# Scan phase of a two-layer model: two decay buffers in place of three, and a new order of the work around them

## What was changed

- All decays go to the two PSUM buffers, by the parity of the step; the SBUF buffer is gone, and with it two waits on it.
- GpSimd makes the C products of steps 3, 5, 8 and 11 (before: 5, 8, 13 and 16).
- silu of z moves from step 11 to step 17 on ScalarE, with a load of the table for exp and ln behind it; at step 11 that load stays, behind the tanh.
- The last tile of z goes to bank 7 instead of 6, after the last graph-convolution tile has been copied out of it; ScalarE copies it at step 1 instead of 0, and the copy of the graph-convolution tile moves from step 1 to step 0.
- The copy of the low rows (dt, B, C) moves from the end of step 11 to step 12, behind the decays of step 14.
- The graph convolution's 22 matmuls all run in steps 16 to 23 (before: three of them in steps 0 and 1 of the next block).

```diff
-ON_POOL = (5, 8, 13, 16)
-SPARE = (13, 16)
-GCN_AT = {16: 4, 17: 1, 18: 4, 19: 2, 21: 2, 22: 3, 23: 3}
-GCN_TAIL = 19
+ON_POOL = (3, 5, 8, 11)
+GCN_AT = {16: 4, 17: 2, 18: 3, 19: 2, 20: 1, 21: 2, 22: 4, 23: 4}
...
 def decay_home(k):
-    return 4 if k in SPARE else 2 * (sum(n not in SPARE for n in range(k)) % 2)
+    return 2 * (k % 2)
...
 u_gp:
-                gp.wait_ge(scan.sem, scan.at(i - 1, SPARE[-1] + 1))
...
 transposes_c:
-            pe.wait_ge(z_kept.sem, z_kept.at(i - 1))
+            pe.wait_ge(z_kept.sem, z_kept.at(i - 1, 2))
...
 z_proj:
-                pe.wait_ge(z_kept.sem, z_kept.at(i, 2))
-            bank = (5, 6, 6)[f]
+                pe.wait_ge(gcn_kept.sem, gcn_kept.at(i - 1))
+                pe.wait_ge(sp_relu.sem, sp_relu.at(i))
+                pe.wait_ge(sp_abs.sem, sp_abs.at(i))
+            bank = 5 + f
...
 mamba_out, m == 0:
+                if more:
+                    pe.wait_ge(z_kept.sem, z_kept.at(i + 1))
...
 body_pe:
-                    if k == 0:
-                        gcn(pe, i - 1, 1 - j, GCN_TAIL, GCN_TAIL + 1)
-                    if k == 1:
-                        gcn(pe, i - 1, 1 - j, GCN_TAIL + 1, 2 * CPROD)
...
 decay:
-            if k == SPARE[0]:
-                for f in range(2):
-                    act.wait_ge(stored[f].sem, stored[f].at(i))
-            if k == SPARE[0] or before not in ON_POOL:
+            if before not in ON_POOL:
                 reset(act, k)
...
 body_act:
-                ahead = k + DA_AHEAD
-                if ahead < STEPS:
-                    if ahead not in SPARE:
-                        decay(act, i, ahead)
-                    if ahead + 1 in SPARE:
-                        decay(act, i, ahead + 1)
-                elif front:
-                    decay(act, i + 1, ahead - STEPS)
-                if k == 0:
+                for n in range(STEPS):
+                    if decay_before(n) == k:
+                        if n > k:
+                            decay(act, i, n)
+                        elif front:
+                            decay(act, i + 1, n)
+                if back and k == 0:
+                    gcn_act(act, i - 1, 1)
+                if k == 1:
                     z_act(act, i, 2)
...
-                if back and k == 1:
-                    gcn_act(act, i - 1, 1)
...
                 if k == 11:
                     if front:
                         xm_silu_act(act, i + 1, 1 - j)
-                    z_silu_act(act, i)
                     if back:
                         tanh_act(act, i - 1)
                     exp_ln_table(act)
-                    if front:
-                        low_act(act, i + 1)
+                if front and k == 12:
+                    low_act(act, i + 1)
+                if k == 17:
+                    z_silu_act(act, i)
+                    exp_ln_table(act)
```

More of the change, by code:

```diff
@@ L96, in decay_before @@
     return n
-assert (STEPS - len(SPARE)) % 2 == 0 and set(SPARE) <= set(ON_POOL)
 def nth(steps, name):
@@ L329, in build @@
         sp1 = front_rows[:, 0:DT3, :]
-        spare = front_rows[:, 4:6, :]
         u_row = lambda f: front_rows[:, (4, 5, 3)[f], :]
@@ L1274, in front_pe, with mamba_out @@
             z_proj(pe, i, j, 1)
-        def mamba_out(pe, i, j, m):
+        def mamba_out(pe, i, j, m, more=True):
             if m == 0:
+                if more:
+                    pe.wait_ge(z_kept.sem, z_kept.at(i + 1))
                 pe.wait_ge(yz.sem, yz.at(i))
@@ L1327, in body_pe @@
             for k in range(STEPS):
-                last_of_tile = k % (2 * GROUPS) == 2 * GROUPS - 1
+                last_of_tile = k in (7, 15)
                 if last_of_tile:
@@ L1409, in _ @@
             body_pe(pe, NB - 1, 1, front=False, front2=False)
-            gcn(pe, NB - 1, 1, GCN_TAIL, 2 * CPROD)
             for m in range(KT):
-                mamba_out(pe, NB - 1, 1, m)
+                mamba_out(pe, NB - 1, 1, m, False)
             for m in range(KT):
@@ L1511, in decay_buf @@
             b = decay_home(k)
-            return spare if k in SPARE else ps[:, b:b + 2, :]
+            return ps[:, b:b + 2, :]
         def reset(act, k):
@@ L1601, in z_act @@
             act.wait_ge(yz.sem, yz.at(i - 1, 1 if f < 2 else 2))
-            nc.scalar.activation(zs[:, f, :], ps[:, (5, 6, 6)[f], :], ACT.Copy).then_inc(z_kept.sem, 1)
+            nc.scalar.activation(zs[:, f, :], ps[:, 5 + f, :], ACT.Copy).then_inc(z_kept.sem, 1)
         def xm_silu_act(act, i, j):
```

## The computation

```python
xz = x @ m_in_w
xm, z = jnp.split(xz, 2, axis=-1)
xm = silu(causal_conv(xm) + m_conv_b)
dt, Bm, Cm = jnp.split(xm @ m_xproj_w, [DT_RANK, DT_RANK + D_STATE], axis=-1)
dt = softplus(dt @ m_dt_w + m_dt_b)
dA = jnp.exp(dt[..., None] * A)                  # the "decays"
dBx = dt[..., None] * Bm[:, :, None, :] * xm[..., None]
h = dAt * h + dBxt                               # one step of the scan over time
y = jnp.einsum('lbdn,bln->bld', hs, Cm)          # the "C products" and their sum over states
y = y + m_D * xm
y = y * silu(z)
x_mamba = y @ m_out_w
gate = sigmoid(x_gcn @ gate_gcn_w + ... + x_mamba @ gate_mamba_w + ...)
fused = gate * x_gcn + (1.0 - gate) * x_mamba
out = layernorm(fused @ out_w + out_b + residual)
```

## Where the time went without the edit

| | before |
|---|---|
| median of 3 runs | 3302.11 us (3300.88 to 3305.76) |
| the profiled execution | 3307.8 us, its span 3305.8 us |
| busy share: TensorE, VectorE, ScalarE, GpSimd | 84%, 56%, 47%, 59% |
| granted TensorE clock, mean | 0.889 |
| scan with decays in PSUM, 128x1024 | 2287 ns mean, x320 |
| C product on VectorE, 128x1024 | 1223 ns mean, x320 |
| B product on GpSimd, 128x1024 | 2467 ns mean, x336 |
| C product on GpSimd, 128x1024 | 2345 ns mean, x64 |
| one exponential of the decays, 128x255 | 459 ns mean, x1408 |

### One profiled run, no edit

The page is one execution under the profiler, slowest core; times in us unless marked ns, Lnnn a source line. Parts: engine busy times, 40 slices in busy tenths (PEclk is TensorE's granted clock), DMA queues, the critical chain, the costliest instruction groups (busy, mean ns, idle before and its releaser), DMA issues. The chain is left out here.

```text
span 3305.8 us, 48900 instructions
## 1 busy us (share of the span) xinstructions
PE 2786.7 (84%) x13980; PEld 1708.9 (52%) x13981; DVE 1842.2 (56%) x2959; ACT 1559.2 (47%) x3453; POOL 1962.9 (59%) x1095
## 2 busy tenths in 40 slices
PE   3679999966888888888888888888656599999998
PEld 3557777732232332333323323322245499999998
DVE  2322222316888888888888888889667511111111
ACT  1212233226667667676676666766433233333332
POOL 5401111107899998899889988899548533333333
PEclk9859999987988989988989889898855599999999
DMA  4310000003333322333323323223033477777675
GB/s 119 105 26 15 9 14 14 10 15 123 109 110 109 109 86 86 104 102 109 101 75 106 109 96 109 92 82 118 17 120 100 127 162 163 162 162 163 163 163 115
DMA packets 169122, 320.32 MB, mean 97 GB/s; under 512 B 27716, under 2 KB 108189, under 8 KB 168774
## 3 DMA queue, kind: packets, MB, share of 16 engines
q1 hardware_dynamic: 140230, 286.95, 28.7%
q0 software_dynamic: 28800, 32.40, 5.3%
HBM read 247.28 MB, written 59.49 MB: 93 GB/s over the span
## 5 line engine op out<-in xcount | busy, mean ns | idle before, releaser
L825 POOL TENSOR_TENSOR arena<-arena 128x1024 f32<-128x1024 f32 x336 | 823.0, 2467 | 23.3 <-DMA arena<-u_scratch 18.7
L1998 DVE TENSOR_TENSOR_SCAN ps<-ps,arena 128x1024 f32<-128x1024 f32 x320 | 731.9, 2287 | 166.7 <-ACT ps L1538 150.4
L1538 ACT ACTIVATE ps<-arena,nega 128x255 f32<-128x255 f32 x1408 | 581.9, 459 | 10.1 <-DVE arena L1998 7.4
L755 POOL DMA_INDIRECT out_dram<-arena x136 | 212.0, 1559 | 466.6 <-DMA out_dram<-arena 232.2
L1321 PE MATMUL ps<-arena,fold 128*32 128x256 f32 x3072 | 267.0, 428 | 195.2 <-DVE arena L2006 102.8
L2006 DVE TENSOR_TENSOR arena<-ps,arena 128x1024 f32<-128x1024 f32 x320 | 391.3, 1223 | 10.1
L1263 PE MATMUL ps<-arena,wconv 128*96 128x512 f32 (+1 forms) x704 | 390.2, 685 | 1.7 <-ACT arena L1627 1.7
L1007 PE MATMUL ps<-arena 96*128 96x128 f32 x3264 | 389.8, 276 | 0.0
L1007 PEld LDWEIGHTS ps<-arena 96*128 96x128 f32 x3264 | 385.6, 193 | 0.0
L1473 ACT ACTIVATE arena<-ps 128x768 f32<-128x768 f32 x136 | 110.3, 811 | 455.0 <-PE ps L1007 455.0
L1321 PEld LDWEIGHTS ps<-arena,fold 128*32 128x32 f32 x3072 | 64.9, 113 | 484.0 <-DVE arena L2006 240.5
(11 more groups left out here) (267 smaller groups left out, 4347.9 us busy)
## 6 DMA issues: line engine op xcount, KB each, us to landing
arena<-w_dram SPq DMA_DIRECT2D x136, 576.0 KB, 4.6
arena<-dt_scratch SPq DMA_DIRECT2D x96, 512.0 KB, 3.8
arena<-u_scratch SPq DMA_DIRECT2D x96, 512.0 KB, 5.1
arena<-bc_scratch SPq DMA_DIRECT2D x120, 256.0 KB, 3.7
arena<-slots_scratch SPq DMA_DIRECT2D x136, 97.0 KB, 3.3
dt_scratch<-arena SPq DMA_DIRECT2D x96, 128.0 KB
u_scratch<-arena SPq DMA_DIRECT2D x96, 128.0 KB
out_dram<-H SPq DMA_DIRECT2D x16, 384.0 KB, 2.6
```

Source lines behind the costliest of these rows:

```text
L755: gp.indirect_dma_start(out=out, out_offset=bass.IndirectOffsetOnAxis(ap=tok_s[j], axis=0), in_=ys[j], in_offset=None, compute_op=ALU.add) ...
L825: nc.gpsimd.tensor_tensor(quarters(hb[k % HRING]), quarters(ub[q % 2]), state_row(Bb[j][m], k), ALU.mult)\
L1538: last = nc.scalar.activation(quarter(buf, s)[:, 1:SEQ], quarter(dtb[q % 2], s)[:, 1:SEQ], ACT.Exp, scale=nega[:, c:c + 1])
L1998: V.tensor_tensor_scan(out=buf if k in ON_POOL else da, data0=da, data1=buf, initial=0.0, op0=ALU.mult, op1=ALU.add).then_inc(scan.sem, 1)
```

## Measured

Change in run time: -1.2%.

The kernel after takes 3265.19 us (3258.18 to 3268.95, 4 runs) against 3301.78 us (3300.88 to 3305.76, 4 runs) of the kernel before on the same chip: a ratio of 0.9884, 95% interval 0.9865 to 0.9904. It is faster by 37 us, about a third of the 105 us forecast. The profiled execution has a span of 3256.2 us.

What follows compares the result with a forecast made beforehand. VectorE was taken to set the pace in the scan phase. Gains of 8.5 us a block less 1.5 us gave 7 us x 15 blocks = 105 us, so 3197 us, range 3150 to 3262.

Steps and rivals of the forecast that it cites:

- The first wait: VectorE's 4.25 us wait for ScalarE's decay of step 3: copying z's last tile one decay later returns about 3.5 us.
- the premise that VectorE sets the pace: In the scan phase VectorE was taken to set the pace, one block of 512 tokens lasting 101.44 us.
- The second wait: VectorE's 4.30 us wait for decays at step 14: moving silu of z and the low-row copy away returns 2 us.
- The third wait: VectorE's 2.96 us wait for the output product: with step 16's product off GpSimd, TensorE reaches it earlier, 2 us back.
- The SBUF scans: Decays in PSUM instead of SBUF end a slowdown of GpSimd products beside such scans; VectorE gains about 1 us there.
- The deduction: 1.5 us off each block: GpSimd's lead shrinks in steps 3 to 11, TensorE waits on C products, small decay waits stay.
- The strongest way to a slower kernel: GpSimd's late product of step 11 holds x projection and ScalarE; VectorE stalls about 10 us: 3325 us; slower had chance 0.12.

Runs made afterwards that it cites:

- the fastest kernel: The kernel after, but with the C product of step 3 made by VectorE, so GpSimd makes three (5, 8, 11): 3204.6 us, ratio 0.9694 to the kernel before.

## Afterwards

### Why the prediction was wrong

**The main cause of the measured outcome.** Two parts pull against each other. Taking the third decay buffer out of SBUF is what makes the kernel faster: with the buffer and GpSimd's products left as before (steps 5, 8, 13 and 16), all the rest of the change gives a ratio of 0.9957 to the kernel before, and the same with all decays in PSUM gives 0.9722 (3210.6 us). Moving the products to steps 3, 5, 8 and 11 then takes about two thirds of that back, to 0.9884 (3265.2 us), and all of it is the product of step 3: with that one made by VectorE instead, the kernel took 3204.6 us. GpSimd is in the middle of three B products when the scan of step 3 ends, and begins this product 3.1 us late. TensorE stands up to 4.15 us at the sum of step 3, runs the next eight convolution matmuls at a lower clock (5.0 to 6.0 us and not 3.7 in 9 of 12 blocks), and hands ScalarE the mamba output product late; ScalarE's decays of step 8 stand behind that copy, and VectorE waits for them (5.17 us in the block read, 3.69 us on average). Made only 2.3 us earlier in GpSimd's own list, the product brought back 44 us.

**The sum against the blocks.** The forecast was 8.5 us won and 1.5 us lost in each block. Measured were 2.1 us won up to step 3 (forecast 3.5), 1.8 us in steps 10 to 14 (forecast 2) and 3.5 us in steps 14 to 19 (forecast 3, as 2 for the output product and 1 for the scans in SBUF), and 4.6 us lost in steps 3 to 10 (forecast 1.5): 2.8 us in place of 7.

**The first wait, 3.5 us expected back at step 3.** Right in mechanism, too large in size. ScalarE no longer waits for the GpSimd product in front of its copy of z, but VectorE's wait shrank only from 4.25 to 1.95 us on average, since the normalisation now waited itself, 2.41 us in the block read, for GpSimd's layernorm tail of another block. The scan of step 3 starts 2.1 us earlier in the block. What the forecast did not ask is whether time won there is kept. Between steps 3 and 9 TensorE has no wait above 0.2 us in the kernel before and none in the fastest kernel, so the premise that VectorE sets the pace does not hold there. In the fastest kernel 1.6 of the 2.2 us won at step 3 are left at step 10; with the buffer and the products as before step 3 came 3.7 us earlier, and only 1.8 us were left. Winning time ahead of a stretch is of full use only if the work within the stretch can start earlier too.

**The second wait, 2 us expected back at step 14 from the moved silu.** The wait fell from 4.30 to 2.31 us, as forecast, and steps 10 to 14 are 1.8 us shorter; with silu and the low rows put back they took 18.1 us again. The time of that kernel, 3273.1 us, can't be told from that of the kernel after, whose step 3 was held longer. The expectation that two more table loads at step 17 would be hidden held (steps 14 to 19 take 21.8 us with them and 21.9 us without), but not for the reason given, since VectorE no longer waits for the output product there.

**The third wait, 2 us expected back because step 16's product leaves GpSimd.** The wait went away, for another reason, and it was 1.57 us on average and not the 2.96 of the block read. With the products of steps 13 and 16 still on GpSimd and only the SBUF buffer gone, steps 14 to 19 take the same 21.9 us as in the kernel after (21.8), against 25.3 before.

**The SBUF scans, about 1 us expected.** Too small by far, and this was the main gain. A scan with decays, input and output in SBUF took 3740 ns on average in the kernel with the buffer put back, against 2279 with the decays in PSUM: 2.9 us a block more of VectorE's time, of which the 2.1 us at step 16 lengthen the block. GpSimd's five B products beside them took 4.1 us more than with PSUM decays (9.04 and 6.74 against 6.99 and 4.67), so the C products and the gate products came later, TensorE was held 2.8 and 2.9 us at the sums of steps 13 and 16 (0.8 and 0.2 us without the buffer), and the step projection and the output product behind it came late. In all the buffer costs 5.8 us a block (100.4 against 94.6). So the last two gains forecast, 2 us for the output product and 1 us for the scans, have one cause. The prediction also set its slow B products, 9.01 us for three, against 2.35 us for one, which is the page's mean of the C products; that of the B products is 2.467 us and holds the slow ones too. The comparison stands all the same: three B products without such a scan took 6.99 us. The Trainium skill, "SBUF — State Buffer", section "Who interferes with whom", says that a VectorE instruction with two SBUF inputs contends with a GpSimd instruction that reads SBUF, and one with at most one SBUF input does not; both sides of that show in these rows.

**The deduction, 1.5 us for the holds on GpSimd.** This is the step that failed. The prediction said that TensorE waits in order on each C product, counted 33 us of GpSimd work against 27 us of VectorE work between steps 3 and 11, and took off 1.5 us, a figure that it did not work out from the two sums. Against the kernel with step 3's product on VectorE, the hold costs 4.1 us a block (98.7 against 94.6). The count over nine steps was an average; it does not show that GpSimd starts the stretch in arrears, with B products of steps 4 to 6 in front of the first C product. Nor is the load of these nine steps the reason: with step 5's product moved to VectorE instead, the kernel took 3258.1 us. GpSimd lost its lead before, when it stood 4.1 to 7.4 us in each block for a load of rows; from there to step 3's product it works 24.6 us without a break. What an earlier load would give was not tried. Last, the 1.5 us had no term for the lower clock behind a hold of TensorE or for the decays behind ScalarE's copy.

With step 3's product alone moved to VectorE the kernel took 3204.6 us, near the forecast of 3197. That the rest of the sum comes so close is in part luck: a first term that was too large and a term for the SBUF scans that was too small made up for each other.

**The strongest way to a slower kernel** was named as a late product of step 11 holding the x projection. That was the right kind of chain at the wrong product: before the sum of step 11 TensorE waited 0.25 us, before that of step 3 4.15 us.

**The late product and the lower clock.** The blocks of one trace tell the two apart. In the kernel after, from the scan of step 3 to that of step 10 it took 27.4 us in the three blocks whose convolution matmuls ran in 3.7 us, and 29.0 to 30.2 us in the other nine; with step 3's product on VectorE it took 24.7 us, and with that product 2.3 us earlier in GpSimd's list 26.0 us. So the late product costs 2.7 us a block by itself, and the lower clock another 1.3 us on average. The length of TensorE's hold is no measure of it: the three blocks had holds of 1.44, 2.27 and 2.74 us and took the same 27.4 us, since the product comes at the same distance behind the scan whenever TensorE arrives.

### What to carry to other kernels

When work is moved to an engine that runs its list in order, look at what stands in its list ahead of the moved item at that moment, not at its load over the stretch, and follow the consumer: a product that began 3.1 us late came out as 4.1 us a block, two engines further on. A helper engine that is idle for part of each block can still be late where it counts. A buffer in SBUF can slow two engines at once where the scan then has both inputs there; the cost is read from the duration of one scan and of the neighbour's products, not from the idle column. Changes that come together should be taken apart even when the sum is a gain: here one of them hid about two thirds of another.

### What the runs showed of the hardware

A short hold of TensorE was paid twice, by the wait and by the clock behind it. Of the 12 steady blocks of the kernel after, nine had the eight convolution matmuls at 5.05 to 6.03 us, with a granted clock of 0.61 to 0.79 over the 6 us from their start, and three at 3.70 to 3.71 us, with a granted clock of 1.00. The holds in front were 2.23 to 4.15 us in the nine and 1.44, 2.27 and 2.74 us in the three, so the length of the hold alone does not decide. With no hold all 13 blocks of the kernel with step 3's product on VectorE had 3.70 to 3.71 us.

A scan with all operands in SBUF and a GpSimd product did not slow each other a little; one waited for the whole of the other. With the buffer put back, the scan of step 13 took 3.35 us where the GpSimd product under way had 1.1 us to go, and that of step 16 4.38 us where it had 2.1 us to go: this rest plus the 2.28 us that such a scan took in the first block, with GpSimd idle. The GpSimd product that came next took 4.4 us and not 2.35. In the kernel before the scan of step 16 took 2.5 us in eight of 12 steady blocks, and in four, as here, GpSimd made two more products first, and the scan took 7.04 to 7.07 us:

```profile
1321.68 7.04 DVE L1998 TENSOR_TENSOR_SCAN arena<-arena 128x1024 f32<-128x1024 f32 x1
...
1321.91 4.66 POOL L825 TENSOR_TENSOR arena<-arena 128x1024 f32<-128x1024 f32 x2
```

Scans that read their decays from PSUM stayed at 2.26 to 2.30 us in every block of every kernel.
